# Autoencoder kernel: fewer and larger transfers, an overlapping last chunk, and w loaded in uneven shares

## What was changed

Each tile of x and y moves in two transfers, of 6144 and 4058 columns, and the buffers are laid out without padding. The first tile of x comes in five transfers of one chunk. The last chunk is the last 2048 columns and overlaps the chunk before it by 38; the rows of w that stand in both are set to zero in the last chunk once w has been transposed for the decoding, and ScalarE writes the overlap in order. w comes chunk by chunk in rows of 2 KB: chunks 0 and 1 in one transfer, chunks 2 and 3 in two transfers each, of 119 and of 9 partitions, and the last chunk in one. The bias comes as four rows of 32 numbers in one transfer, and VectorE transposes it. GpSimd sets fewer regions, and TensorE waits for the identity alone before its 16 (before: 20) warming transposes.

```diff
-    WARM = 20
+    WARM = 16
+    MOVES = [0, 3]
+    W_EVEN = 2
+    W_ROWS = [slice(0, 119), slice(119, P)]
...
-    def part_cols(c):
-        return slice((c - c % 2) * CHUNK, min(V, (c - c % 2 + 2) * CHUNK))
-    def part_chunks(c):
-        return 1 if c == CHUNKS - 1 else 2
+    def chunk_cols(c):
+        start = min(c * CHUNK, V - CHUNK)
+        return slice(start, start + CHUNK)
+    def move_cols(k):
+        return slice(MOVES[k] * CHUNK, V if k + 1 == len(MOVES) else MOVES[k + 1] * CHUNK)
+    def move_stop(k):
+        return CHUNKS if k + 1 == len(MOVES) else MOVES[k + 1]
...
-        x_sb = sb("x_sb", [P, 2 * CHUNKS, CHUNK])
-        y_sb = sb("y_sb", [P, 2 * CHUNKS, CHUNK])
+        x_sb = sb("x_sb", [P, 2, CHUNKS * CHUNK])
+        y_sb = sb("y_sb", [P, 2, CHUNKS * CHUNK])
...
-        bias = sb("bias", [P, 1])
+        bias_rows = sb("bias_rows", [P, D])
+        bias = sb("bias", [P, D])
...
-        last = (CHUNKS - 1) * CHUNK
-        rows_each = CHUNK_BLOCKS
-        whole = (V - last) // rows_each
-        spread = whole // 16 * 16
-        left = V - last - whole * rows_each
-        w_loads = [(w_sb[:, 0:CHUNKS - 1, :, :].rearrange("p (a c) m d -> p a (c m d)", c=2),
-                    w[0:last, :].rearrange("(a p m) d -> p a (m d)", p=P, m=2 * rows_each))]
-        w_end_loads = [
-            (w_sb[0:spread, CHUNKS - 1, :, :].rearrange("p m d -> p (m d)"),
-             w[last:last + spread * rows_each, :].rearrange("(p m) d -> p (m d)", m=rows_each)),
-            (w_sb[spread:whole, CHUNKS - 1, :, :].rearrange("p m d -> p (m d)"),
-             w[last + spread * rows_each:V - left, :].rearrange("(p m) d -> p (m d)", m=rows_each)),
-            (w_sb[whole:whole + 1, CHUNKS - 1, 0:left, :].rearrange("p m d -> p (m d)"),
-             w[V - left:V, :].rearrange("(p m) d -> p (m d)", m=left)),
-        ]
+        stored = [sem(f"stored{i}") for i in range(2 * len(MOVES))]
+        w_rows = w[0:(CHUNKS - 1) * CHUNK, :].rearrange("(c p m) d -> p c (m d)", c=CHUNKS - 1, p=P)
+        w_end_rows = w[chunk_cols(CHUNKS - 1), :].rearrange("(p m) d -> p (m d)", p=P)
+        again, again_rows = divmod((CHUNKS - 1) * CHUNK - chunk_cols(CHUNKS - 1).start, CHUNK_BLOCKS)
...
-            def load(t, parity, c):
-                cols = part_cols(c)
-                sp.dma_start(part_of(x_sb, parity, c)[:, 0:cols.stop - cols.start],
-                             x_tiles[t, :, cols]).then_inc(x_loaded[parity * CHUNKS + c], 16)
+            def load(t, parity, k):
+                cols = move_cols(k)
+                sp.dma_start(x_sb[:, parity, cols], x_tiles[t, :, cols]).then_inc(x_loaded[parity * len(MOVES) + k], 16)
+            def load_first(c):
+                cols = slice(c * CHUNK, min(V, (c + 1) * CHUNK))
+                sp.dma_start(x_sb[:, 0, cols], x_tiles[0, :, cols]).then_inc(x_first[c], 16)
             def tile_step(t, parity):
-                for c in range(0, CHUNKS, 2):
-                    sp.wait_ge(round_turned, ROUNDS * t + (c + part_chunks(c)) * CHUNK_ROUNDS)
-                    load(t + 2, parity, c)
-            for t in range(2):
-                for c in range(0, CHUNKS, 2):
-                    load(t, t, c)
-                    if (t, c) == (0, 0):
-                        for to, rows in w_loads:
-                            sp.dma_start(to, rows).then_inc(w_loaded, 16)
-                if t == 0:
-                    sp.wait_ge(w_padded, 1)
-                    for to, rows in w_end_loads:
-                        sp.dma_start(to, rows).then_inc(w_end_loaded, 16)
+                for k in range(len(MOVES)):
+                    sp.wait_ge(round_turned, ROUNDS * t + move_stop(k) * CHUNK_ROUNDS)
+                    load(t + 2, parity, k)
+            load_first(0)
+            load_first(1)
+            sp.dma_start(w_sb[:, 0:W_EVEN, :, :].rearrange("p c m d -> p c (m d)"), w_rows[:, 0:W_EVEN, :]
+                         ).then_inc(w_loaded, 16)
+            load_first(2)
+            for c in range(W_EVEN, CHUNKS - 1):
+                for rows in W_ROWS:
+                    sp.dma_start(w_sb[rows, c, :, :].rearrange("p m d -> p (m d)"), w_rows[rows, c, :]
+                                 ).then_inc(w_odd_loaded, 16)
+            sp.dma_start(w_sb[:, CHUNKS - 1, :, :].rearrange("p m d -> p (m d)"), w_end_rows
+                         ).then_inc(w_end_loaded, 16)
+            load_first(3)
+            load_first(4)
+            for k in range(len(MOVES)):
+                load(1, 1, k)
             with sp.Fori(0, (TILES - 2) // 2) as i:
                 for e in range(2):
                     tile_step(2 * i + e, e)
-            for parity in range(2):
-                for c in range(0, CHUNKS, 2):
-                    sp.wait_ge(stored[parity * CHUNKS + c], 16 * TILES // 2)
+            for each in stored:
+                sp.wait_ge(each, 16 * TILES // 2)
...
-            nc.gpsimd.memset(w_sb[:, CHUNKS - 1, :, :], 0.0).then_inc(w_padded, 1)
-            for parity in range(2):
-                step(nc.gpsimd.memset(x_sb[:, parity * CHUNKS + CHUNKS - 1, V - last:], 0.0))
             step(nc.gpsimd.memset(ident[:, :], 0.0))
-            step(nc.gpsimd.affine_select(out=ident[:, :], in_=ident[:, :], compare_op=ALU.not_equal, fill=1.0,
-                                         base=0, pattern=[[-1, P]], channel_multiplier=1))
+            nc.gpsimd.affine_select(out=ident[:, :], in_=ident[:, :], compare_op=ALU.not_equal, fill=1.0,
+                                    base=0, pattern=[[-1, P]], channel_multiplier=1).then_inc(ident_ready, 1)
+            nc.gpsimd.memset(bias_rows[:, :], 0.0).then_inc(bias_zeroed, 1)
...
-                if c % 2 or c == CHUNKS - 1:
-                    cols = part_cols(c)
-                    act.wait_ge(probs_ready, EVACS * (CHUNKS * t + c + 1))
-                    act.dma_start(y_tiles[t, :, cols], part_of(y_sb, parity, c)[:, 0:cols.stop - cols.start]
-                                  ).then_inc(stored[parity * CHUNKS + c - c % 2], 16)
+                for k in range(len(MOVES)):
+                    if c + 1 == move_stop(k):
+                        act.wait_ge(probs_ready, EVACS * (CHUNKS * t + c + 1))
+                        act.dma_start(y_tiles[t, :, move_cols(k)], y_sb[:, parity, move_cols(k)]
+                                      ).then_inc(stored[parity * len(MOVES) + k], 16)
...
-                if uses is not None and c % 2 == 0:
-                    act.wait_ge(stored[parity * CHUNKS + c], 16 * uses)
+                if uses is not None and c in MOVES:
+                    act.wait_ge(stored[parity * len(MOVES) + MOVES.index(c)], 16 * uses)
                 act.wait_ge(logits_ready, CHUNKS * t + c + 1)
-                cols = part_of(y_sb, parity, c).rearrange("p (g a v) -> p a g v", g=G, v=BANK)[:, c % 2, :, :]
+                cols = y_sb[:, parity, chunk_cols(c)].rearrange("p (g v) -> p g v", v=BANK)
                 per = G // EVACS
-                for e in range(EVACS):
+                for n, e in enumerate((1, 0) if c == CHUNKS - 1 else (0, 1)):
+                    if n and c == CHUNKS - 1:
+                        act.wait_ge(probs_ready, EVACS * (CHUNKS * t + c))
                     nc.scalar.activation(cols[:, e * per:(e + 1) * per, :],
                                          logits[:, e * per * BANK:(e + 1) * per * BANK].rearrange(
                                              "p (g v) -> p g v", v=BANK),
                                          ACT.Sigmoid).then_inc(probs_ready, 1)
-                    if e == 0 and (uses is not None or c or parity):
+                    if n == 0 and (uses is not None or c or parity):
...
-            for g in range(G):
-                act.dma_start(bias[g * D:(g + 1) * D, 0:1], b.rearrange("(d o) -> d o", o=1)).then_inc(bias_loaded, 16)
-            act.wait_ge(consts_ready, 1)
+            act.wait_ge(bias_zeroed, 1)
+            act.dma_start(bias_rows[0:P:D, :], bass.AP(tensor=b.tensor, offset=b.offset, ap=[[0, G], [1, D]])
+                          ).then_inc(bias_loaded, 16)
+            act.wait_ge(ident_ready, 1)
...
-                nc.vector.transpose(w_cols[:, first:stop, :].rearrange("k c v -> k (c v)").rearrange(
-                                        "k (i m) -> k m i", i=D),
-                                    w_sb[:, first:stop, :, :].rearrange("p c m d -> p (c m) d")
-                                    ).then_inc(w_cols_ready, stop - first)
+                for c in range(first, stop):
+                    nc.vector.transpose(w_cols[:, c, :].rearrange("k (i m) -> k m i", i=D), w_sb[:, c, :, :]
+                                        ).then_inc(w_cols_ready, 1)
...
+                if r == 3 * CHUNK_ROUNDS - 2:
+                    dve.wait_ge(bias_loaded, 16)
+                    nc.vector.transpose(bias[:, :], bias_rows[:, :]).then_inc(bias_ready, 1)
                 if r == 4 * CHUNK_ROUNDS - 2:
```

(51 more changed lines are left out.)

## What the kernel has to compute

```python
# x: 1024 x 10202 float32, w: 10202 x 32 float32, b: 32 float32
h = jax.nn.sigmoid(x @ w + b)
y_pred = jax.nn.sigmoid(h @ w.T)      # 1024 x 10202 float32
```

## The kernel as it stood

| what | value |
|---|---|
| time before, median of 3 runs | 212.09 us (211.91 to 212.23) |
| profiled execution, its own time | 212.17 us |
| profiled execution, span of the trace | 210.4 us |
| TensorE matmuls busy | 179.4 us (85%) |
| VectorE busy | 100.7 us (48%) |
| ScalarE busy | 87.3 us (41%) |
| GpSimd busy | 2.9 us (1%) |
| moved by DMA | 85.06 MB in 7544 packets, mean 404 GB/s |
| mean granted TensorE clock | 0.948 |

### Its profile

How to read it: one execution, slowest core, us unless ns; L and a number is a source line. 1 busy time by engine, 2 the same in 40 slices (tenths; PEclk the granted TensorE clock), 3 DMA queues, 4 the chain that set the end, 5 groups by cost and what they waited for, 6 DMA issues and landing times.

```text
span 210.4 us, 5520 instructions
## 1 busy us (share of the span) xinstructions
PE 179.4 (85%) x2276; PEld 130.0 (62%) x2276; DVE 100.7 (48%) x161; ACT 87.3 (41%) x100; POOL 2.9 (1%) x14
## 2 busy tenths in 40 slices
PE   1876999999999999999999999999999999764000
PEld 1766888776777667776777677767776766310000
DVE  0072666865466545665566546664567545000000
ACT  2041320333734363535353435443554345699000
POOL 5000000000000000000000000000000000000000
PEclk9996999999999999999999999999999999799555
DMA  7799999999999999999999999999999999999980
GB/s 224 287 442 388 427 413 430 425 431 422 427 416 437 418 432 424 429 421 435 431 422 434 428 429 430 418 440 429 434 426 429 425 430 411 392 413 434 425 342 22
DMA packets 7544, 85.06 MB, mean 404 GB/s; under 512 B 1006, under 2 KB 1007, under 8 KB 3436
## 3 DMA queue, kind: packets, MB, share of 16 engines
q1 hardware_dynamic: 3884, 43.09, 49.3%
q10 hardware_dynamic: 3648, 41.79, 47.0%
HBM read 43.09 MB, written 41.79 MB: 403 GB/s over the span
## 4 chain that ended last, share of the span: by engine, by line
PE 78%; DMA 7%; ACT 5%; issue 2%; SPq 0%; ACTq 0%
PE work_ps L330 40%; PE work_ps L337 18%; PE logit_ps L356 17%; DMA x_sb<-in_r_x_dram 7%; ACT y_sb L210 5%; PE work_ps L356 1%; PE work_ps L345 1%; ACT h_sb L223 0%; SPq L149 0%; ACTq L192 0%; SPq L136 0%; ACTq L247 0%; ACTq L205 0%; ACTq L222 0%
## 5 line engine op out<-in xcount | busy, mean ns | idle before, releaser
L266 DVE COPY turned<-work_ps 128x512 f32<-128x512 f32 x150 | 93.9, 684 | 75.2 <-PE work_ps L330 75.1
L210 ACT ACTIVATE y_sb<-logit_ps 128x1024 f32<-128x1024 f32 x74 | 72.0, 1027 | 75.8 <-PE logit_ps L356 75.8
L330 PEld LDWEIGHTS work_ps<-ident,x_sb 128*128 128x128 f32 x640 | 78.9, 195 | 30.3 <-issue 21.9
L330 PE MATMUL work_ps<-ident,x_sb 128*128 128x128 f32 x640 | 90.5, 291 | 3.9 <-DMA x_sb<-in_r_x_dram 3.9
L356 PE MATMUL logit_ps<-w_cols,h_sb 32*128 32x512 f32 x296 | 43.0, 651 | 2.4 <-ACT y_sb L210 2.4
L337 PE MATMUL work_ps<-turned,w_sb 128*32 128x128 f32 x1280 | 43.4, 276 | 0.5 <-ACT h_sb L223 0.5
L337 PEld LDWEIGHTS work_ps<-turned,w_sb 128*32 128x32 f32 x1280 | 32.6, 110 | 10.1 <-ACT h_sb L223 5.3
L356 PEld LDWEIGHTS logit_ps<-w_cols,h_sb 32*128 32x128 f32 x296 | 11.8, 186 | 11.8 <-issue 6.7
L200 ACT COPY turned<-work_ps 128x512 f32<-128x512 f32 x10 | 5.9, 587 | 17.5 <-PE work_ps L330 17.5
L379 PE MATMUL work_ps<-ident 128*128 128x128 f32 x20 | 3.9, 380 | 4.4 <-POOL same_d L179 4.4
L223 ACT ACTIVATE h_sb<-work_ps,bias 128x128 f32<-128x128 f32 x8 | 2.9, 367 | 10.5 <-PE work_ps L345 10.5
(11 more groups left out here) (9 smaller groups left out, 1.6 us busy)
## 6 DMA issues: line engine op xcount, KB each, us to landing
x_sb<-in_r_x_dram SPq DMA_DIRECT2D x16, 2048.0 KB, 23.0
out_dram<-y_sb ACTq DMA_DIRECT2D x16, 2048.0 KB, 18.2
x_sb<-in_r_x_dram SPq DMA_DIRECT2D x8, 1005.0 KB, 25.8
out_dram<-y_sb ACTq DMA_DIRECT2D x8, 1005.0 KB, 18.3
w_sb<-in_L_rec_w_dram SPq DMA_DIRECT2D x1, 1024.0 KB, 11.2
w_sb<-in_L_rec_w_dram SPq DMA_DIRECT2D x1, 224.0 KB
bias<-in_L_rec_b_dram ACTq DMA_DIRECT2D x4, 0.1 KB, 7.8
w_sb<-in_L_rec_w_dram SPq DMA_DIRECT2D x1, 26.0 KB
```

Source lines behind the costliest of these rows:

```text
L210: nc.scalar.activation(cols[:, e * per:(e + 1) * per, :], logits[:, e * per * BANK:(e + 1) * per * BANK].rearrange("p (g v) -> p g v", v=B ...
L266: nc.vector.tensor_copy(turned[:, slot, :], bank[:, :]).then_inc(round_copied, 1)
L330: ins = nc.tensor.transpose(bank[:, j * P:(j + 1) * P], blocks[:, m, :], ident[:, :])
```

## Measured

Run time went up by 0.73%.

The changed kernel takes 213.53 us, median of 7 runs (213.14 to 214.08); the kernel before, timed beside it, 212.09 us. The ratio is 1.0073, 95% interval 1.0061 to 1.0084: 1.44 us slower.

A forecast was written before the change was run, and what follows sets the result against it. The prediction took the DMA engines, full at 420 to 430 GB/s from 10 to 204 us, as the bound, so only the edges could move: 212.09 - 1.2 - 0.3 - 0.5 = 210.1 us, range 208.2 to 211.8.

The forecast's parts named there:

- The uneven shares spare the late engine, 1.2 us gained: Tail: the engine ending some 4 us late skips the 119- and 9-row transfers, 33 KB less, 1.2 us gained; 3 in 4.
- Fewer transfers, no 4-byte bias rows and a better start, 0.3 + 0.5 us gained: All engines: 42 transfers instead of 56, fewer small packets, 0.3 us; start, 8 to 10 us: new load order returns 0.5 us.
- The DMA engines stay full to the end, so the coarser stores cost nothing and TensorE's start matters little: 10 to 204 us: DMA full at 420 to 430 GB/s; coarser end stores cost nothing, an earlier TensorE gives little by itself.
- The strongest way to the other side: Late engine takes 17 of 119 rows, 1.5 us more; 2 KB rows slow start 0.5 us: 213.8 us; slower given 0.09.

## Looking back

### Why the prediction was wrong

**The main cause is the load of half of w in pieces of 119 and 9 partitions.** With that one line put back the changed kernel took 211.05 us instead of 213.53; put alone into the kernel before, the uneven load took it from 212.03 to 216.9 us. With pieces of 112 and 16 partitions in place of 119 and 9 the time was 211.2 us, so it is these sizes and not the cut into two. The traces show two effects:

- *For some five us every engine is slow.* While the pieces are under way the DMA engines show as fully busy but move about half: 237 GB/s from 12 to 16 us, with one transfer of 128 partitions for each chunk 425 GB/s, at the same share of 1.06. Rows of x take nearly twice as long too (559 against 314 ns for 8 KB), though they have nothing to do with w. Over 10 to 18 us the changed kernel moves some 0.98 MB less than with even shares (2 us x 29, 4 us x 188 and 2 us x 84 GB/s), 2.3 us of DMA at 428 GB/s.
- *Seven of the 16 engines are set back against the others, to the end of the loads.* In the trace each engine closes its share of a transfer with a packet of 4 bytes. Transfers of 128 partitions have 16 of them; a piece of 119 and one of 9 have 16 together (25 transfers of the load queue leave 368; with 112 and 16 they leave 400), so they run on few engines each. After them the load of x for chunk 4 is done on nine engines by 20.75 us, eight of these from 19.49 to 19.91, and on seven from 21.92 to 22.34 us. With even shares 15 engines are done with it within 0.5 us.

*The uneven shares spare the late engine, 1.2 us gained.* This is the step that failed, and a term of +2.5 us stands in its place. In the kernel before, one of the 16 engines ended some 5 us after most others and set the span. The prediction gave 3 in 4 that this late engine takes no part in the pieces of 119 and 9, so that it has fewer bytes to move, and took the rate of an engine, 27 GB/s, as given. Neither held. The rate fell on all engines. And the late engine had more to do, not less: at the last gap between stores it is done with its old work 7.7 us after the first engine is, with even shares and with 112 and 16 5.3 us. The 2.4 us between are as much as the set-back of the seven, as if the late engine were one of them; which engine a packet ran on is not in the traces, so that stays an inference.

*Fewer transfers, no 4-byte bias rows and a better start, 0.3 + 0.5 us gained.* With w in even shares the rest of the change makes the kernel 1.0 us faster than before (ratio 0.9958, 0.9942 to 0.9975). That the sum of 0.8 us comes near is partly luck, for the kernel gets there by another way. The 0.3 us rested on no row, and no run parts it from the rest. The start gave more than 0.5: from 0 to 10 us the changed kernel moves 321 GB/s, before 246, 0.75 MB more, 1.8 us at 428 GB/s. But 15 of the engines end later all the same (with even shares at 207.3 us, before most ended by 204.6), which is the coarse stores' doing, for with a third store for each tile they end at 204.9. The gain at the end is the late engine's alone, at 207.4 us in place of 209.4.

*The DMA engines stay full to the end, so the coarser stores cost nothing and TensorE's start matters little.* The premise was wrong. It leaned on TensorE ending some ten us before the last store, at 194.71 us. Only its transposes end so early; its last matmuls in the kernel before are these, 2.5 us ahead of that store:

```profile
191.07 1.14 PE L356 MATMUL logit_ps<-w_cols,h_sb 32*128 32x512 f32 x8 [0.69 <-ACT y_sb L210]
```

In the changed kernel no store is issued from 171.23 to 183.16 us, the loads are over, and 279 GB/s are moved from 175 to 185 us (399 before). What follows is set by when TensorE and ScalarE hand over the last two tiles: some 10.4 MB are stored after 183.16 us, 24.4 us at 428 GB/s, and 15 engines stop by 208.5 us. But the dry stretch was no loss on balance, for in it the late engine can catch up. With a third store for each tile the kernel took 214.15 us, not less, and with even shares 210.64 against 211.05 us, within the intervals: there 15 engines were done 2.4 us sooner, and the late one trailed them by 3 us.

*How the start reaches the end 190 us later.* The set-back of the seven engines lasts: in the changed kernel the last load of x is done on eight engines by 159.2 us, on seven from 162.3 to 162.6 us, and on one at 165.6 us; with 112 and 16 it is done on 14 engines by 159.8 us and on the last at 161.7. Then comes the dry stretch. Times from the packet records, in us:

| pieces of w | late engine done with the old store | others begin the next store | 15 engines end | last engine ends | time of that execution |
|---|---|---|---|---|---|
| 119 and 9 | 186.1 | 184.0 | 208.5 | 210.8 | 213.53 |
| 112 and 16 | 183.2 | 183.7 | 208.2 | 208.4 | 211.09 |
| 128 | 182.4 | 182.8 | 207.3 | 207.4 | 210.12 |

With even shares, and with 112 and 16, the late engine has caught up before the next store begins, and all engines end together. With 119 and 9 it is 2.0 us short of that, and these come back at the end as 2.3 us in which it works alone. TensorE's lateness does little: with 112 and 16 the last store is issued at 196.01 us, with 119 and 9 at 196.29, and of the 2.4 us between these two executions only some 0.3 can be that. This chain is read from the traces; no run changes the late engine's work by itself.

*The strongest way to the other side* was put at 213.8 us: the late engine is one of those with 17 of the 119 rows and pays 1.5 us for it, and rows of 2 KB cost 0.5 us. The time came out near it, and its first half is what the traces point to, at more than 1.5 us. The rows of 2 KB cost nothing that shows (425 GB/s with even shares).

Why 119 and 9 slow every engine is argued, not shown, for no trace here names engines or the partitions' ports. The Trainium skill, DMA: Bandwidth & Descriptors, The descriptor swizzle, says that in a transfer to 128 partitions each engine writes one port of SBUF of its own; its section Back-pressure in remote DMA says, of transfers between cores, that a saturated port clogs the path back to the source engines and to those that share that path. A full share at half the rate agrees with engines that crowd onto the same ports, but no run here tests it.

### What to carry to other kernels

Give a transfer all 128 partitions where you can: the split into 119 and 9 cost 2.5 us in one kernel and 4.9 us in the other, and it slowed all engines, not only those with more rows. A split into 112 and 16, the only other one tried, lost some rate at the start and no time. When a profile shows a full DMA share, read the GB/s beside it; full and slow is its own finding. And before calling a kernel bound by DMA to the end, look for the last long gap between stores once the loads are over: what follows it goes by when the stores are issued, and by which engine still has old work then.

### What the runs showed of the hardware that was not expected

- Uneven transfers slow the packets of all engines: 237 and 238 GB/s at shares of 1.06 and 1.02, in two kernels, with rows of 2 KB and of 4 KB, against 425 and 434 GB/s. A row of 8 KB of another transfer took 559 ns in place of 309.
- What engines fall behind at the start they seem to keep: seven were 2.4 us behind the others at 22 us, and seven were 3 to 4 us behind at 162 us. Only a stretch in which the queues ran dry brought the engines together.
- Two busy queues seem to share the engines by the length of their rows. With x in three loads beside y in two stores, the median from issue to landing of a tile's largest load went from 24.0 to 27.8 us though it was smaller, that of its largest store from 19.0 to 15.9 us, TensorE starved, and the kernel took 218.86 us. With y in three stores beside x in two loads it was the reverse, 17.5 us for loads and 21.8 for stores. The Trainium skill, DMA: Bandwidth & Descriptors, Queues, rings and completion order, says that an engine goes round its queues packet by packet; these numbers agree. No run changes the length of the rows alone.
- One engine ended 5 us behind most others before the change, and nothing tried at the start made it less late; only the dry stretch let it catch up. What makes it late stayed open.
